# Wider recurrence and spike products, and an unread product, in slots 16 to 28 of a fused four-layer kernel

**Profiler page.** The page is one execution under the profiler, slowest core; times in us unless marked ns, Lnnn a source line. Parts: engine busy times, 40 slices in busy tenths (PEclk is TensorE's granted clock), DMA queues, the critical chain, the costliest instruction groups (busy, mean ns, idle before and its releaser), DMA issues.

```text
span 366.7 us, 22372 instructions; the slowest of 8 cores (364.4 to 366.7 us)
## 1 busy us (share of the span) xinstructions
PE 339.9 (93%) x8902; PEld 327.3 (89%) x8902; DVE 289.3 (79%) x1667; ACT 257.1 (70%) x1227; POOL 206.4 (56%) x401
## 2 busy tenths in 40 slices
PE   3699999899999999999999999999999999889894
PEld 2588898899999999999999999999999998879783
DVE  3887899487457799875667798987988989989874
ACT  4465888577766677765577788886978786777814
POOL 2745458313631267338834587577656756797752
PEclk9999999999999999999999999999999999999986
DMA  7867434001000100020001000010002000110003
GB/s 191 236 199 194 156 92 112 8 6 60 5 4 4 62 4 5 4 61 5 4 4 62 4 4 5 14 51 5 2 5 63 4 6 2 60 31 4 3 2 115
DMA packets 7560, 17.07 MB, mean 47 GB/s; under 512 B 1824, under 2 KB 4000, under 8 KB 7456
## 3 DMA queue, kind: packets, MB, share of 16 engines
q1 hardware_dynamic: 7376, 15.64, 14.9%
q10 hardware_dynamic: 80, 0.00, 0.0%
HBM read 14.55 MB, written 1.08 MB: 43 GB/s over the span
## 4 chain that ended last, share of the span: by engine, by line
PE 77%; DVE 8%; issue 5%; ACT 5%; POOL 3%; DMA 1%; POOLq 0%; ACTq 0%; DVEq 0%
PE rnn_bank L592 22%; PE hid_bank L592 22%; PE spike_bank L592 15%; PE y_bank L592 15%; PE hid_bank L704 2%; DVE hid_lo L1157 1%; POOL hid L1278 1%; ACT h_split L836 1%; DMA small<-small_w 1%; DVE w_split L1128 1%; DVE h_split L1060 1%; DVE dve_bank L1037 1%; DVE u_mem L1079 1%; POOL tap_sum L1289 0%; ACT hid L870 0%
## 5 line engine op out<-in xcount | busy, mean ns | idle before, releaser
L592 PE MATMUL rnn_bank<-h_split,wh_split 128*128 128x40 f16 (+1 forms) x3060 | 125.1, 179 | 9.0 <-ACT h_split L836 3.1
L592 PE MATMUL hid_bank<-stream_split,w_split 128*128 128x128 f16 (+1 forms) x1728 | 119.1, 213 | 1.9 <-DVE act_g L1137 1.3
L592 PEld LDWEIGHTS rnn_bank<-h_split,wh_split 128*128 128x128 f16 x3060 | 106.7, 97 | 15.7 <-ACT h_split L836 4.5
L592 PEld LDWEIGHTS hid_bank<-stream_split,w_split 128*128 128x128 f16 x1728 | 91.9, 98 | 2.5 <-DVE act_g L1137 1.6
L592 PE MATMUL spike_bank<-spikes,v_split 128*128 128x40 f16 (+1 forms) x2040 | 91.2, 179 | 1.8 <-issue 0.8
L836 ACT ACTIVATE h_split<-rnn_bank 128x8 f16<-128x8 f32 x255 | 45.1, 177 | 66.0 <-PE rnn_bank L592 63.6
L592 PE MATMUL y_bank<-hid_hi,w_split 128*128 128x128 f16 (+1 forms) x864 | 89.8, 213 | 1.2 <-DVE hid_lo L1157 0.9
L1278 POOL TENSOR_TENSOR hid<-hid,gates_all 128x256 f32<-128x256 f32 (+1 forms) x72 | 57.8, 804 | 42.7 <-ACT hid L870 26.2
L1289 POOL TENSOR_TENSOR tap_sum<-tap_sum,tap_product 128x128 f32<-128x128 f32 (+3 forms) x114 | 65.5, 585 | 22.6 <-ACT tap_product L893 22.4
L592 PE MATMUL y_bank<-hid_lo,w_split 128*128 128x128 f16 (+1 forms) x432 | 74.0, 213 | 0.0
L1037 DVE SCALAR_TENSOR_TENSOR dve_bank<-stream,small,dve_bank 128x128 f32<-128x128 f32 (+3 forms) x212 | 73.5, 388 | 0.0
(11 more groups left out here) (143 smaller groups left out, 469.7 us busy)
## 6 DMA issues: line engine op xcount, KB each, us to landing
rows<-big_w SPq DMA_DIRECT2D x14, 512.0 KB, 4.2
gates_all<-gates_scratch SPq DMA_DIRECT2D x7, 512.0 KB, 4.2
small<-small_w SPq DMA_DIRECT2D x1, 772.0 KB, 8.2
stream<-x_t SPq DMA_DIRECT2D x2, 256.0 KB, 4.1
gates_all<-gates_scratch SPq DMA_DIRECT2D x2, 256.0 KB, 4.0
out_t<-stream SPq DMA_DIRECT2D x2, 256.0 KB, 3.1
small<-small_w SPq DMA_DIRECT2D x1, 384.0 KB, 3.4
stream<-x_t SPq DMA_DIRECT2D x1, 384.0 KB, 4.3
```

Source lines behind the costliest of these rows:

```text
L592: last = nc.tensor.matmul(out, w, v, start=first and j == 0, stop=j == len(pairs) - 1, skip_group_check=True)
```

**Timings so far.**

| what | value |
|---|---|
| median of 3 runs | 368.37 us (367.7 to 370.08) |
| profiled execution's own time | 368.52 us |
| its span, slowest core | 366.7 us (cores: 364.4 to 366.7) |
| TensorE busy | 93%, 8902 products |
| VectorE / ScalarE / GpSimd busy | 79% / 70% / 56% |
| granted clock, mean by core | 0.988 to 0.993 |
| chain that ended last | PE 77%, DVE 8%, issue 5%, ACT 5% |

**Computes.**

```python
# L0: recurrence, h0 = c; position t gets the state before step t
h = tanh(x_t @ Wx.T + h @ Wh.T)
# L1: spikes, u0 = s0 = c
u = a * (u - s) + (1 - a) * (x_t @ W.T + s @ Vz);  s = (u - 1 > 0)
# L2: two shared experts (silu(x w1) * (x w3)) w2, eight routed ones gelu(x r1) r2,
#     of which the top two by sigmoid((x, c) @ W_router.T) + bias count; sum / 4
# L3: 32-tap convolution over time whose taps are the rows of c, softplus/tanh
#     projections, a scan state = decay * state + dt * b_t * u_t, y = c_t * state, y @ Wo
x = x + L0(x);  x = x + L1(x);  x = x + L2(x);  x = x + L3(x)
```

**Patch.** In slots 16 to 28 each recurrence and spike product takes up to 8 steps, 32 columns, instead of 4; the extra ones land in columns already read, as they do from slot 29 on. In 11 of these 13 slots (not in those where the spikes' inputs are computed, g = 18 and 26) one more product follows the spikes' products: 192 columns of `wx_split`'s high half with a block of the same tile as weights, written to the third `hid_bank`, which nobody reads before it is overwritten.

```diff
+KEPT_BUSY, BUSY_STEPS, BUSY_COLS = range(16, 29), 8, 192
...
 def steps_at(g):
 
-    return WARM_STEPS if g >= MOE_FROM[0] else 1
+    return WARM_STEPS if g >= MOE_FROM[0] else BUSY_STEPS if g in KEPT_BUSY else 1
...
-        ps_y = view(y_bank, P)
+        ps_y, ps_unread = view(y_bank, P), hid_bank[-1][:, 0:BUSY_COLS]
...
+            def keep_busy():
+
+                products(ps_unread, [(wx_split[0][:, 0, 0:P], wx_split[0][:, 1, 0:BUSY_COLS])])
+
...
                     spike_step(s)
+                if g in KEPT_BUSY and s % SPIKE_STEPS:
+                    keep_busy()
```

**Forecast.** The prediction took the recurrence to bound slots 16 to 28 and TensorE at its lower level slots 29 to 32. It summed 368.4 - 1.6 + 0.4 = 367.2 us and predicted 367.1 us, 8 in 10 between 365.6 and 368.8.

**Outcome.** The edit hardly moved the run time (+0.38%).

The changed kernel took 370.36 us (median of 20 runs) against 368.95 us before (20 runs): a ratio of 1.0038, with an interval of 1.0024 to 1.0052. The ratios leave out the few slow executions (of the changed kernel two of 20), the longest of which had one die at a granted clock near 0.84. It is 1.4 us slower, inside the "within 1%" that was forecast, but on the other side and outside the range.

A forecast was written before the change was run, and what follows sets the result against it.

The forecast's parts named there:

- The early clock: TensorE's level: dense work from 22.1 us instead of 33.6 should bring it up near 28 us, ahead of slot 29.
- the delay of 6 us: TensorE before the change: the level rose some 6 us after dense work began at 33.6 us; assumed the same from 22.1 us.
- The gain of 1.6 to 1.9 us in slots 29 to 34: Slots 29 to 32: products 1.2 us, recurrences and spike steps 0.7 us, 1.9 us on the chain, counted as 1.6 us.
- the 1.6 us that were counted: Gain entered in the sum: 1.9 us on the chain, less because weight splits of VectorE end some waits soon after.
- The cost in slots 16 to 28: Wider products cost 0.03 us a slot, 0.3 us until the level is up; the unread product 0.1 us in all.
- the sum's term: Slots 16 to 28: the 0.4 us added for cost, 0.3 us for width and 0.1 us for the unread product.
- The step that failed: Behind the changed slots: all later work hangs on slots, so the shift should reach the end; sum 367.2 us.
- The way to the other side: Level not up before slot 29, unread product delaying each recurrence 0.07 us, width 0.03 us: 13 x 0.1, 369.7 us.

The follow-up runs named there:

- the wide products alone: The changed kernel without the unread product, the 32 columns kept: 369.2 us, ratio 1.0012 (0.9991 to 1.0033) to the kernel before.
- the 22 instructions late: The kernel before with 11 pairs of instructions (unread products of 4 columns) added in slots 61 to 71: 372.15 us, ratio 1.0045 (1.0018 to 1.0072).

**Why the prediction was wrong.**

The forecast was 367.1 us, 1.3 us faster, and the change came out 1.4 us slower (370.36 against 368.95 us, ratio 1.0038, 1.0024 to 1.0052).

**Main cause.** TensorE fetches its instructions in blocks of 256 (71 packets of 16 KB come for the core's 18,187 TensorE records, and the stops stand at every 256th instruction), and the 11 added products and their 11 weight loads moved every later block boundary by 22 instructions. With the same 22 instructions reduced to 4 columns, and the recurrence and spike products left at 4, the kernel took 370.63 us (ratio 1.0059, 1.0032 to 1.0086): the positions alone cost 2.2 us. The loss has two places. In slots 34 to 60 the cores stop more at the ends of blocks, 2.4 us in the mean core, with or without the work, against 1.2 before, and the slots take 27.9 us, with the 4-column products 28.2, against 26.9. Between slots 205 and 210 GpSimd needs the gates of the next chunk of experts, which a store of 4 KB and a load of 512 KB bring; the packet of a block now starts about 1 us after that store is issued, while it is under way, the store lands after 3.2 us instead of 1.4, GpSimd waits, and the slots 205 to 210 take 6.45 us instead of 5.71. The 22 instructions put into slots 61 to 71 of the old kernel left slots 34 to 60 at 26.8 us, with 1.1 us of stops, and brought back the second loss (6.76 us; ratio 1.0045, 1.0018 to 1.0072). At the end near slot 37, where all eight cores stop now, the two kernels with the later weight loads cut short show why: unstopped, the block lasts 4.3 us in the changed kernel and 4.7 in the old one, and the packet for the next starts 1.3 us into it instead of 0.6, which leaves 3.0 and 4.1 us. The packet's 1.0 us and 1.2 us or more to the first instruction fit into either, but with the full loads the packet starts at 2.8 us in the changed kernel and 2.2 in the old, and then only the old one has the time. For the other ends this wasn't worked out. Why the fetch and the small store hold each other up, whether by a shared DMA engine or in another way, wasn't separated.

**The early clock came, less evenly than forecast.** The forecast had the clock up near 28 us and ahead of slot 29, some 6 us after dense work begins. It rose at 26.2 to 35.1 us in the eight cores, against 38.1 to 40.2 before, and 3.9 to 12.1 us after slot 16's tanh, and it fell back for a while in four of them; so the delay of 6 us isn't one that can be carried over. It had been read too long as well: on the slowest core of the kernel before, the granted clock's first record stands at 38.3 us, 4.7 us after 33.6, and not at 39.6. The gain of 1.6 to 1.9 us in slots 29 to 34 was there in the five cores that met no stop: 5.5 us against a mean of 7.1. In the mean of eight cores it was 0.76 us, half of the 1.6 us that were counted.

**The cost in slots 16 to 28 was small,** as forecast: 0.16 us against the kernel before, and 0.4 us, just the sum's term, against a kernel that is the same up to slot 61 and took 11.80 us there. The two differ by the scatter of single executions. With the wide products alone the time was 369.2 us (ratio 1.0012, not separable from none).

**The step that failed** is the last one, that all later work hangs on slots, so that the shift reaches the end. It put everything behind slot 32 at nothing: neither a cost of the 22 instructions for the blocks behind them (measured 2.2 us) nor a loss of the gain on the way (0.76 us of 1.6 arrived) stands in the sum. Slots don't only wait for data. An early clock makes TensorE reach the end of a block sooner, and the next block comes at its own pace. With 40 columns in slots 16 to 28 and no added instruction, so that all boundaries stayed, the clock rose early in seven cores, four of them gained about 1.3 us by slot 32, lost it at the next block, one in a single stop of 2.26 us, and the time was that of the kernel before (1.0007, 0.9982 to 1.0032). With the later weight loads cut to an eighth of their columns no stop of over 0.2 us was left at block ends in slots 29 to 45 of the changed kernel, and slots 29 to 34 took 5.5 to 5.7 us in all cores, against a mean of 6.9 in the old kernel with the same loads. Even then the changed kernel was only level with it (368.37 against 368.11 us), since slots 34 to 60 and 205 to 210 gave the gain back. The trace of the kernel before held a sign: on its slowest core TensorE idled 0.33 us at slot 29 and 0.16 us at slot 33, both put down to "issue".

**The slowest core counts.** Two of the eight cores stopped for 1.07 and 1.56 us at slot 29 and then ran at a granted clock of 0.50 for 6.8 and 3.4 us. They became the slowest, 368.7 and 368.4 us, while the best one took 362.5. Over the timed runs (18 of the changed kernel, 34 of the kernel before) the mean core took 0.9 us more (366.06 against 365.16) and the slowest one 1.4 us more (368.4 against 367.0); the fastest didn't gain (363.4 against 363.0).

**The way to the other side** that was named, a clock that stays low and an unread product in the way of each recurrence, didn't happen.

**What stays open.** The early clock seems worth some 0.8 us at equal positions (1.0059 with the work left out, 1.0038 with it), but the intervals overlap. In single profiled executions slots 60 to 200 differ by up to 1.3 us between kernels. Part of it is stops at block ends, in the mean core 0.8 us before, 0.15 in the changed kernel and 0.9 with the 22 instructions late; but with the wide products alone, which leave the boundaries in place, they were 0.4, so the positions don't explain all of it.

**What to carry to other kernels.**

Adding instructions to a long unrolled stream changes more than the time that they take. Before a small gain is credited to the work of added instructions, or its loss blamed on it, run the same count with next to no work in them: here that alone cost 2.2 us (1.2 to 3.2), no less than the 1.4 us (0.9 to 1.9) of the whole change, as far as the intervals tell. Where a faster engine is to gain a few microseconds while large loads run, look first for idle time put down to "issue", and at which instruction number it comes; and with several cores judge by the slowest: here five of eight cores had the whole gain by slot 34, and the time still rose.

**What the runs showed of the hardware.**

- TensorE's first instruction of a block of 256 came more than 1.1 us after the block's packet had landed, in all cores of all traces. Where TensorE had stopped for over 0.5 us there (141 times), it came 1.2 to 1.6 us after. In the changed kernel, with weight loads in flight (DMA share 0.6), that packet started on average 2.8 us after the block before was begun, and with the loads cut short 1.3 us (blocks begun at 36 to 42 us); in the kernel before it was 2.1 and 0.6 us.
- The granted clock reads 1.00 up to the first recorded change, whatever the level: before, twelve products of 64 columns took 0.64 us under a 1.00; on core 2 of the changed kernel they took 0.64 us under a 0.50. The Trainium skill ("TensorE: Matmul & The Clock Gate", What's actually happening) says that the slow level is the default and activity lifts it; the rise with dense products and the falls at stops of 1.07 and 1.56 us agree. Not every stop lowers it: with 40 columns and no unread product, core 0 stopped for 2.26 us at 40 us and the granted clock stayed at 1.00.
- The level can fall without a stop: core 7 of the changed kernel rose at 26.2 us, fell to 0.50 at 29.6 and rose again at 33.0, all within slots that kept their pace.
- At one and the same chunk a store of 4 KB landed after 1.4 us in 32 cores, where the next packet of instructions, of 16 KB, started 1.4 us or more behind its issue, and after 3.0 to 3.6 us in 32 cores where it started 0.8 to 1.6 us behind it.
